# Head of a conditioned feed-forward kernel rebuilt: batch 0 among the weight blocks, the shift as row sums on VectorE, eight batches shifted in DRAM

## The chip, the cores and the metric

The kernel runs on one core of one Trainium2 chip. The metric is the device time of one execution in microseconds (us). Three runs of the kernel before gave 1199.55, 1199.6 and 1200.51 us, so a median of 1199.6 us.

## The reference

`x` has 128 batches of 128 channels by 1024 columns, all float32. Cut to what is computed:

```python
w, b = weights[subjects], bias[subjects]            # 8 subjects, one per batch
h = einsum('bct,bcd->bdt', x, w) + b[:, :, None]    # 128 x 1024 for a batch
mean, var = mean(h, -1), mean(square(h - mean), -1)
hn = (h - mean) * rsqrt(var + 1e-5) * ln_weight + ln_bias
out = x + einsum('bsk,ok->bso', hn, sign(weight)) * max(abs(weight)) * gamma + beta
```

`weight` is 1024 x 1024. The term that comes from `ln_bias`, plus `beta`, is the same for every row and batch: for each of the 1024 output columns one number, here called the shift. It is max|weight| * gamma * (row sum of sign(weight) * ln_bias) + beta.

## The kernel before, in words

The work is tiled by batch: one batch is one 128 x 1024 tile in each step. For batch b:

- SyncE (SP) loads x (`load`, L159) into one of four slots `xs`.
- ScalarE (ACT) sums the rows and subtracts the mean (`centre`, L220: `x_copy`, `x_mean_neg`, `xc`). Since the mean over the 1024 columns is taken out of x and of the bias, h needs no mean of its own.
- TensorE (PE) multiplies by the subject's 128 x 128 weights: `project` (L289), eight 128 x 128 matmuls into `h_ps`.
- VectorE (DVE) adds the bias (`take_h`, L385, gives `h`).
- ACT multiplies by `ln_weight` (eight instructions, `hw`), rounds it to a high part (`hi`) and squares h (`sq`).
- DVE subtracts to the low part (`low_part`, L404, gives `lo`), and sums the squares in groups (`sum_partitions`, L412). SP sends these sums through DRAM (`regroup_squares`, L168: `sq_dram`, `sq_own`), DVE adds them (`variance`, L423), GpSimd (POOL) makes `rstd` (L558).
- PE does the large product (`large_product`, L301): 32 matmuls of 512 columns, hi and lo against the turned signs `signT`, into one of two halves of `big_ps`.
- DVE scales it by `rstd` and `out_gain` (`scale_product`, L368), adds x (`add_x`, L376, gives `ys`), and has added the shift to x before (`shift_x`, L398). SP stores `ys`, and only then loads the x of batch b + 4 into the slot that has come free.

The order on each engine is written out by hand. PE does `project(i+1)`, then `large_product(i)`. ACT does `centre(i+2)`, then hw, hi, sq of batch i+1. DVE's window i (L495) is: scale(i-1), take_h(i+1), add_x(i-1), variance(i), shift_x(i+1), low_part(i+1), sum_partitions(i+1). An engine that waits holds back everything behind it. Below, LP(i) is the large product of batch i.

The head prepares the constants. The weight comes in eight blocks of 128 rows (`w_rows`). For each block ACT takes the sign (L261), PE turns it by eight transposes (L339), DVE keeps it in `signT` (`keep`, L430), and DVE takes the block's largest magnitude (`block_max`, L441). The maximum over the partitions is made by POOL (L548). The shift is made by PE as one more large product: `ln_bias` is spread into `hw[:, 1]`, split into hi and lo, multiplied (`large_product(-1, 1)`, L345), then scaled (L483) and added to beta (L487). `project(0)` stands inside that product.

## Time and profile before

| what | value |
|---|---|
| time of the profiled execution | 1200.54 us |
| its span on the core | 1198.8 us |
| PE busy | 1179.8 us, 98% of the span |
| weight loads of PE, beside it | 1011.7 us, 84% |
| DVE busy | 970.8 us, 81% |
| ACT busy | 901.7 us, 75% |
| POOL busy | 186.2 us, 16% |
| DMA | 141.22 MB, 118 GB/s over the span |

How to read it: the span is what lies between the first and the last instruction, 1.7 us less than the time of that execution. PE's share is near one, so nearly every microsecond is one of PE's; what the other engines do matters only where PE waits for them. PE's idle time stands almost wholly in the first 65 us and at the very end. The chain that ended last is 95% "issue" and tells little here, so the timelines of the engines are read instead.

### The profile page before, as it was taken

To read this page: it belongs to the slowest core of one execution; us is meant where nothing else is said; L and a number is where in the kernel's file an instruction comes from. 1 tells how busy PE (TensorE), PEld (TensorE's weight loads), DVE (VectorE), ACT (ScalarE), POOL (GpSimd) and SP (SyncE) were. 2 spreads that over 40 slices of the span, in tenths; PEclk is the share of its full clock that TensorE was granted. 3 is DMA by queue.
4 is the path that set the end of the run, shared out by engine and by line. 5 is a ranking of instruction groups with operands and counts; after the bars stand their busy time and mean duration, and the time that the engine had idled before them with its cause. 6 is when DMAs were issued, how large, how long until landed. Compare 5 with 4: busy or idle time off the path is not lost.

```text
span 1198.8 us, 21279 instructions
## 1 busy us (share of the span) xinstructions
PE 1179.8 (98%) x6240; PEld 1011.7 (84%) x6241; DVE 970.8 (81%) x1051; ACT 901.7 (75%) x1802; POOL 186.2 (16%) x137
## 2 busy tenths in 40 slices
PE   5999999999999999999999999999999999999998
PEld 4888888888888888888888888888888888888886
DVE  7888888878888878878878888887887888888786
ACT  6677877777777777777777777777777777777773
POOL 0011111111111111111111111111111111111111
PEclk8999999999999999999999999999999999999999
DMA  7143343343343333334334334333333433433342
GB/s 281 47 131 106 114 132 105 116 130 105 105 137 109 105 123 123 105 120 126 105 105 139 107 105 131 115 106 121 125 105 110 129 113 105 134 112 105 118 128 70
DMA packets 133884, 141.22 MB, mean 118 GB/s; under 512 B 98545, under 2 KB 99570, under 8 KB 133874
## 3 DMA queue, kind: packets, MB, share of 16 engines
q1 hardware_dynamic: 131792, 141.09, 37.6%
q10 hardware_dynamic: 2082, 0.01, 0.1%
q8 instruction: 5, 0.08, 0.0%
q14 instruction: 5, 0.04, 0.0%
HBM read 73.67 MB, written 67.37 MB: 118 GB/s over the span
## 4 chain that ended last, share of the span: by engine, by line
issue 95%; PE 1%; DVE 1%; DMA 1%; POOL 1%; POOLq 1%; ACT 0%; SPq 0%; DVEq 0%
POOL rstd L558 1%; PE big_ps L317 1%; DMA w_rows<-in_L_ffn_weight 1%; DVE signT L433 0%; PE h_ps L296 0%; POOLq L563 0%; POOLq L555 0%; ACT w_sign L261 0%; DMA sq_own<-sq_dram 0%; DVE scaled L531 0%; DMA sq_dram<-sq_group 0%; DVE ys L535 0%; DVE h L393 0%; SPq L177 0%; DVE lo L409 0%
## 5 line engine op out<-in xcount | busy, mean ns | idle before, releaser
L317 PE MATMUL big_ps<-signT,hi 128*128 128x512 f32 x2064 | 650.4, 396 | 4.6 <-DVE signT L433 2.5
L317 PE MATMUL big_ps<-signT,lo 128*128 128x512 f32 x2064 | 639.1, 390 | 0.0
L317 PEld LDWEIGHTS big_ps<-signT,lo 128*128 128x128 f32 x2064 | 387.7, 188 | 82.6
L317 PEld LDWEIGHTS big_ps<-signT,hi 128*128 128x128 f32 x2064 | 378.6, 188 | 78.2 <-issue 3.0
L247 ACT ACTIVATE hw<-h,lnw_t 128x128 f32<-128x128 f32 x1024 | 313.9, 389 | 75.9 <-DVE h L393 75.3
L558 POOL TENSOR_TENSOR rstd<-var_eps,neg_half 128x1 f32<-128x1 f32 x128 | 185.1, 1446 | 972.7 <-DVE var_eps L428 964.4
L224 ACT ACTIVATE x_copy<-xs 128x1024 f32<-128x1024 f32 x128 | 135.4, 1058 | 187.3 <-DMA xs<-in_x 187.3
L296 PEld LDWEIGHTS h_ps<-subj_w,xc 128*128 128x128 f32 x2048 | 250.0, 193 | 9.9
L296 PE MATMUL h_ps<-subj_w,xc 128*128 x2048 | 250.7, 276 | 0.0
L409 DVE TENSOR_TENSOR lo<-hw,hi 128x1024 fp32r<-128x1024 f32 x129 | 157.8, 1224 | 30.6 <-ACT hi L239 28.9
L373 DVE SCALAR_TENSOR_TENSOR scaled<-big_ps,rstd,out_gain 128x1024 f32<-128x1024 f32 x127 | 162.2, 1277 | 12.3 <-issue 10.6
L393 DVE TENSOR_TENSOR h<-h_ps,bias_dev 128x1024 f32<-128x1024 f32 x128 | 156.2, 1221 | 17.9 <-PE h_ps L296 17.1
L415 DVE TRANSPOSE_TENSOR_REDUCE sq_turn<-sq 128x32 f32<-128x1024 f32 x128 | 158.4, 1238 | 0.0
L401 DVE TENSOR_TENSOR xs<-xs,out_shift 128x1024 f32<-128x1024 f32 x128 | 155.5, 1216 | 0.0
L382 DVE TENSOR_TENSOR ys<-scaled,xs 128x1024 f32<-128x1024 f32 x127 | 154.5, 1216 | 0.0
L232 ACT ACTIVATE xc<-xs,x_mean_neg 128x1024 f32<-128x1024 f32 x128 | 147.5, 1153 | 6.5
L239 ACT ACTIVATE hi<-hw 128x1024 fp32r<-128x1024 f32 x129 | 137.1, 1062 | 4.1
L428 DVE TENSOR_REDUCE var_eps<-sq_own 128x1 f32<-128x5 f32 x128 | 20.2, 158 | 141.0 <-DMA sq_own<-sq_dram 141.0
L255 ACT ACTIVATE sq<-h 128x1024 f32<-128x1024 f32 x128 | 133.7, 1044 | 0.0
L420 DVE TENSOR_REDUCE sq_group<-sq_turn 128x4 f32<-128x32 f32 x128 | 27.0, 211 | 15.5
L227 ACT ACTIVATE x_mean_neg<-x_sum 128x1 f32<-128x1 f32 x128 | 26.0, 203 | 4.0
L224 ACT ACTIVATION_READ_ACCUMULATOR x_copy<-xs 128x1 f32 x128 | 23.8, 186 | 0.0
(26 smaller groups left out, 51.5 us busy)
## 6 DMA issues: line engine op xcount, KB each, us to landing
xs<-in_x SPq DMA_DIRECT2D x128, 512.0 KB, 3.9
out<-ys SPq DMA_DIRECT2D x127, 512.0 KB, 2.9
sq_own<-sq_dram SPq DMA_DIRECT2D x512, 0.5 KB, 2.0
w_rows<-in_L_ffn_weight SPq DMA_DIRECT2D x8, 512.0 KB, 8.1
sq_dram<-sq_group SPq DMA_DIRECT2D x128, 2.0 KB, 1.4
subj_w<-in_L_cond_weights SPq DMA_DIRECT2D x1, 512.0 KB, 12.8
bias_dev<-in_fside_8xS SPq DMA_DIRECT2D x1, 512.0 KB, 13.6
out_gain<-in_L_ffn_gamma SPq DMA_DIRECT2D x1, 512.0 KB, 8.7
```

Of the source, the lines that this page charges most:

```text
L224: nc.scalar.activation(x_copy[:], xs[:, u % UNROLL, :], ACT.Copy, accum_out=x_sum[:, par:par + 1]).then_inc(summed, 1)
L232: nc.scalar.activation(xc[:, par, :], xs[:, u % UNROLL, :], ACT.Identity, bias=x_mean_neg[:, par:par + 1]).then_inc(centred, 1)
L247: last = nc.scalar.activation(hw[:, par, k * P:(k + 1) * P], h[:, par, k * P:(k + 1) * P], ACT.Copy, scale=lnw_t[:, k:k + 1])
L296: last = nc.tensor.matmul(h_ps[:, k * P:(k + 1) * P], xc[:, par, k * P:(k + 1) * P], subj_w[:, bass.ds(s, 1), :].rearrange("c a d -> c (a ...
L317: return nc.tensor.matmul(big_ps[:, par, o:o + HALF], part[:, par, k * P:(k + 1) * P], signT[:, k, o:o + HALF], start=(k == 0 and part is hi),
L373: nc.vector.scalar_tensor_tensor(scaled[:], big_ps[:, par, :], rstd[:, par:par + 1], out_gain[:], ALU.mult, ALU.mult).then_inc(big_read, 1)
L382: nc.vector.tensor_tensor(ys[:, u % 2, :], scaled[:], xs[:, u % UNROLL, :], ALU.add)\
L393: nc.vector.tensor_tensor(h[:, par, :].rearrange("p (k d) -> p k d", k=K), h_ps[:].rearrange("p (k d) -> p k d", k=K), bias_dev[:, bass.ds ...
L401: nc.vector.tensor_tensor(xs[:, u % UNROLL, :], xs[:, u % UNROLL, :], out_shift[:], ALU.add).then_inc(shifted, 1)
L409: nc.vector.tensor_tensor(lo[:, par, :], hw[:, par, :], hi[:, par, :].bitcast(f32), ALU.subtract).then_inc(lo_done, 1)
L415: nc.vector.tensor_reduce(sq_turn[:], sq[:].rearrange("p (n d) -> p n d", d=Q), AX.X, ALU.add, apply_transpose=True).then_inc(sq_turned, 1)
L558: nc.gpsimd.tensor_tensor(rstd[:, par:par + 1], var_eps[:], neg_half[:], ALU.pow).then_inc(rstd_done, 1)
```

## The change

Head. SP loads two weight blocks, then x of batch 0, the subject weights and the bias, then the other six blocks. ACT and PE handle batch 0 among the sign and transpose steps. `hw` and `lo` of batch 0 are made by two POOL instructions. The first large product is that of batch 0, its first 512 columns ahead of the last 512, with `project(1)` inside it. The large product for the shift is gone.

Maximum over partitions. POOL's all-reduce is replaced by a trip through DRAM (`w_max_dram`, broadcast back to `w_max_rows`) and a DVE reduction.

Shift. `ln_b` is broadcast to all partitions (into a used weight block). DVE makes for each weight block one product with its row sum (`dot_with_lnb`), two at the end of each of the windows 2 to 5; `make_shift` ends it in column form. SP writes it to DRAM and broadcasts it to `out_shift`. Batches 0 to 7 are stored without the shift, and POOL later adds the shift to them in DRAM by eight accumulating DMAs. From batch 8 on `shift_x(i-1)` stands in DVE's window ahead of `add_x(i-1)`, where before `shift_x(i+1)` stood behind the variance.

The diff, cut to its core:

```diff
 (SP)
-            for j in range(K):
+            def load_weights(j):
                 sp.dma_start(w_rows[:, j, :], weight[j * P:(j + 1) * P, :]).then_inc(w_loaded[j], 16)
+            load_weights(0)
+            load_weights(1)
             load(0, 0)
             sp.dma_start(subj_w[:], cond_w...)
             sp.dma_start(bias_dev[:], bias...)
+            for j in range(2, K):
+                load_weights(j)
             load(1, 1)
             sp.dma_start(out_gain[:], gamma.partition_broadcast(P)).then_inc(gamma_loaded, 16)
-            sp.dma_start(out_shift[:], beta.partition_broadcast(P)).then_inc(beta_loaded, 16)
...
+            sp.wait_ge(w_max_step, 1)
+            sp.wait_ge(signed, 1)
+            sp.dma_start(lnb_row, ln_b.partition_broadcast(P)).then_inc(lnb_loaded, 16)
             regroup_squares(0, first=True)
+            sp.wait_ge(w_max_step, K + 1)
+            sp.dma_start(w_max_dram.rearrange("(p a) -> p a", a=1), w_max_row[:]).then_inc(w_max_put, 16)
+            sp.wait_ge(w_max_put, 16)
+            sp.dma_start(w_max_rows[:], w_max_dram.partition_broadcast(P)).then_inc(w_max_got, 16)
             regroup_squares(1)
+            for b in range(LATE):
+                turn_around(b, b % UNROLL)
+                if b == 5:
+                    sp.wait_ge(shift_step, 2)
+                    sp.dma_start(shift_dram.rearrange("(k p) -> p k", p=P), shift_col[:],
+                                 allow_slow_non_contiguous=True).then_inc(shift_put, 16)
+                if b == 6:
+                    sp.wait_ge(shift_put, 16)
+                    sp.dma_start(out_shift[:], shift_dram.partition_broadcast(P)).then_inc(shift_loaded, 16)
...
 (ACT)
+            sign(0)
+            sign(1)
             centre(0, 0, 1, False)
+            for j in range(2, 7):
+                sign(j)
+            high_part(0, 0, False)
+            sign(7)
             centre(1, 1, 1, False)
+            square(0, 0, first=True)
...
 (PE)
+            turn(0)
+            turn(1)
+            project(0, 0, first=True)
+            for j in range(2, K):
+                turn(j)
+            first_large_product()
-            large_product(-1, 1, False, with_projection_of_0=True)
...
 (DVE)
+            def dot_with_lnb(j):
+                dve.wait_ge(signed, K)
+                dve.wait_ge(lnb_loaded, 16)
+                if j:
+                    dve.wait_ge(lnb_step, j)
+                nc.vector.scalar_tensor_tensor(lnb_signed, w_sign[:, j, :], 1.0, lnb_row,
+                                               ALU.mult, ALU.mult, accum_out=lnb_dot[:, j:j + 1])\
+                  .then_inc(lnb_step, 1)
+            def finish(b, u, stores, late):
+                if late:
+                    shift_x(b, u)
+                add_x(b, u, stores, late)
...
-            def window(i, u, stores, steady):
+            def window(i, u, stores, late):
                 scale_product(i - 1, u - 1)
                 take_h(i + 1, u + 1, True)
-                add_x(i - 1, u - 1, stores)
+                finish(i - 1, u - 1, stores, late)
                 variance(i)
-                shift_x(i + 1, u + 1)
                 low_part(i + 1, (u + 1) % 2, True)
                 sum_partitions(i + 1)
+            for i in range(2, LATE + 1):
+                window(i, i, (i - 1) // 2 if i >= 3 else None, False)
+                if i <= 5:
+                    dot_with_lnb(2 * i - 4)
+                    dot_with_lnb(2 * i - 3)
+                if i == 5:
+                    make_shift()
...
 (POOL)
-            nc.gpsimd.partition_all_reduce(w_max_all[:], w_max_row[:], P, bass.bass_isa.ReduceOp.max)
+            nc.gpsimd.tensor_tensor(hw[:, 0, :]..., h[:, 0, :]..., lnw_t[:]...broadcast_to([P, K, P]),
+                                    ALU.mult).then_inc(hw_done, 1)
+            nc.gpsimd.tensor_tensor(lo[:, 0, :], hw[:, 0, :], hi[:, 0, :].bitcast(f32), ALU.subtract)
...
+            def shift_late(b):
+                pool.wait_ge(shift_loaded, 16)
+                pool.wait_ge(y_stored[b % 2], 16 * (b // 2 + 1))
+                pool.dma_start(out[b, :, :], out_shift[:], accum_op=ALU.add).then_inc(late_shifted, 16)
```

The order on DVE, first in the kernel before, its window 3 (the last one ahead of the loop), from the scaling of batch 2 on:

```order
L373 SCALAR_TENSOR_TENSOR scaled<-big_ps,rstd,out_gain 128x1024
L388 TENSOR_LOAD subj_id
L388 ISA x2
L393 ISA
L393 TENSOR_TENSOR h<-h_ps,bias_dev 128x1024
L382 TENSOR_TENSOR ys<-scaled,xs 128x1024
L428 TENSOR_REDUCE var_eps<-sq_own 128x1
L401 TENSOR_TENSOR xs<-xs,out_shift 128x1024
L409 TENSOR_TENSOR lo<-hw,hi 128x1024
L415 TENSOR_REDUCE sq_turn<-sq 128x32
L420 TENSOR_REDUCE sq_group<-sq_turn 128x4
```

The same window 3 in the changed kernel (its own line numbers; the fourth last row is `lo`, the last is the pair of products with `ln_bias`):

```order
L437 SCALAR_TENSOR_TENSOR scaled<-big_ps,rstd,out_gain 128x1024
L453 TENSOR_LOAD subj_id
L453 ISA x2
L458 ISA
L458 TENSOR_TENSOR h<-h_ps,bias_dev 128x1024
L447 TENSOR_TENSOR ys<-scaled,xs 128x1024
L495 TENSOR_REDUCE var_eps<-sq_own 128x1
L476 TENSOR_TENSOR lo<-hw,hi 128x1024
L482 TENSOR_REDUCE sq_turn<-sq 128x32
L487 TENSOR_REDUCE sq_group<-sq_turn 128x4
L556 SCALAR_TENSOR_TENSOR w_rows,lnb_dot<-w_sign,w_rows 128x1024 x2
```

The shift of x has left the window, and two 128 x 1024 products stand between the sums of one batch and the scaling and taking of the next. The same stretch inside the changed kernel's loop, which runs windows 9 to 124:

```order
L437 SCALAR_TENSOR_TENSOR scaled<-big_ps,rstd,out_gain 128x1024
L453 ISA
L453 TENSOR_LOAD subj_id
L453 ISA x2
L454 REGISTER_ALU
L458 ISA
L458 TENSOR_TENSOR h<-h_ps,bias_dev 128x1024
L466 TENSOR_TENSOR xs<-xs,out_shift 128x1024
L444 REGISTER_ALU
L447 TENSOR_TENSOR ys<-scaled,xs 128x1024
L492 REGISTER_ALU
L495 TENSOR_REDUCE var_eps<-sq_own 128x1
```

Here the shift of x (L466) stands ahead of `ys`, whose end lets SP store and load; before, it stood behind `var_eps`.

## Rows read from the trace of the kernel before

**Rows 1.** Timeline of PE, middle: start us, us, engine, line, operation
```profile
605.49 1.95 PE L296 MATMUL h_ps<-subj_w,xc 128*128 x16
...
614.56 1.95 PE L296 MATMUL h_ps<-subj_w,xc 128*128 x16
```

**Rows 2.** Timeline of PE, head, with [idle before it, and what ended it]
```profile
19.50 1.22 PE L317 MATMUL big_ps<-signT,hi 128*128 128x512 f32 x2 [2.47 <-DVE signT L433]
21.37 3.62 PE L296 MATMUL h_ps<-subj_w,xc 128*128 x16
...
33.00 0.71 PE L317 MATMUL big_ps<-signT,hi 128*128 128x512 f32 x2
...
52.85 0.70 PE L317 MATMUL big_ps<-signT,hi 128*128 128x512 f32 x2 [1.47 <-issue]
...
71.54 0.71 PE L317 MATMUL big_ps<-signT,hi 128*128 128x512 f32 x2
```

**Rows 3.** Timeline of ACT, head
```profile
15.29 1.06 ACT L261 ACTIVATE w_sign<-w_rows 128x1024 bf16<-128x1024 f32 x1 [0.32 <-DMA w_rows<-in_L_ffn_weight]
16.71 1.06 ACT L224 ACTIVATE x_copy<-xs 128x1024 f32<-128x1024 f32 x1 [0.36 <-DMA xs<-in_x]
```

**Rows 4.** Timeline of ACT, middle of the span
```profile
614.63 1.06 ACT L224 ACTIVATE x_copy<-xs 128x1024 f32<-128x1024 f32 x1 [1.29 <-DMA xs<-in_x]
...
616.12 1.15 ACT L232 ACTIVATE xc<-xs,x_mean_neg 128x1024 f32<-128x1024 f32 x1
617.95 2.45 ACT L247 ACTIVATE hw<-h,lnw_t 128x128 f32<-128x128 f32 x8 [0.67 <-DVE h L393]
620.43 1.06 ACT L239 ACTIVATE hi<-hw 128x1024 fp32r<-128x1024 f32 x1
```

**Rows 5.** Timeline of DVE, middle of the span
```profile
608.72 1.22 DVE L382 TENSOR_TENSOR ys<-scaled,xs 128x1024 f32<-128x1024 f32 x1
...
615.50 1.28 DVE L373 SCALAR_TENSOR_TENSOR scaled<-big_ps,rstd,out_gain 128x1024 f32<-128x1024 f32 x1 [0.36 <-issue]
616.70 1.22 DVE L393 TENSOR_TENSOR h<-h_ps,bias_dev 128x1024 f32<-128x1024 f32 x1
...
619.80 1.22 DVE L401 TENSOR_TENSOR xs<-xs,out_shift 128x1024 f32<-128x1024 f32 x1
621.52 1.23 DVE L409 TENSOR_TENSOR lo<-hw,hi 128x1024 fp32r<-128x1024 f32 x1 [0.51 <-ACT hi L239]
622.67 1.24 DVE L415 TRANSPOSE_TENSOR_REDUCE sq_turn<-sq 128x32 f32<-128x1024 f32 x1
...
624.15 1.28 DVE L373 SCALAR_TENSOR_TENSOR scaled<-big_ps,rstd,out_gain 128x1024 f32<-128x1024 f32 x1
```

**Rows 6.** Timeline of POOL, head
```profile
1.47 0.29 POOL L544 TENSOR_SCALAR_AFFINE_SELECT ident<-ident 128x128 bf16<-128x128 bf16 x1 [0.51 <-POOL ident L542]
```

**Rows 7.** PE in stretches of 1 us: stretch, length, busy (x), clock, DMA share, GB/s
```profile
25.00:26.00 1.00, 1.00 (x5) 0.96 0.13 37
```

**Rows 8.** Timeline of DVE, head
```profile
34.84 0.15 DVE L475 TENSOR_REDUCE w_max_row<-w_max 128x1 f32<-128x8 f32 x1
35.62 0.75 DVE L478 TENSOR_SCALAR out_gain<-out_gain,w_max_all 128x1024 f32<-128x1024 f32 x1 [0.62 <-POOL w_max_all L548]
...
49.20 1.22 DVE L382 TENSOR_TENSOR ys<-scaled,xs 128x1024 f32<-128x1024 f32 x1
```

**Rows 9.** Page, part 6: DMA issues, KB each, median us to landing
```profile
sq_own<-sq_dram SPq DMA_DIRECT2D x512, 0.5 KB, 2.0
...
sq_dram<-sq_group SPq DMA_DIRECT2D x128, 2.0 KB, 1.4
```

**Rows 10.** All instructions of the tile xs: its loads, issue to landing
```profile
DMA to landing us min/median/max: 3.6/3.9/12.5
```

**Rows 11.** Timeline of DVE, end of the span
```profile
1192.55 0.16 DVE L428 TENSOR_REDUCE var_eps<-sq_own 128x1 f32<-128x5 f32 x1 [2.18 <-DMA sq_own<-sq_dram]
1193.37 0.75 DVE L531 SCALAR_TENSOR_TENSOR scaled<-big_ps,rstd,out_gain 128x512 f32<-128x512 f32 x1 [0.66 <-POOL rstd L558]
```

More of the change, by code:

```diff
@@ L235, in high_part, with square, scale_and_square @@
             def high_part(b, par, steady):
+                act.wait_ge(hw_done, b + 1)
                 if steady:
-                    act.wait_ge(big_done, b)
+                    act.wait_ge(big_done, b - 1)
                 nc.scalar.activation(hi[:, par, :], hw[:, par, :], ACT.Copy).then_inc(hi_done, 1)
-            def scale_and_square(b, par, steady, first=False):
+            def square(b, par, first=False):
+                if not first:
+                    act.wait_ge(sq_turned, b)
+                nc.scalar.activation(sq[:], h[:, par, :], ACT.Square, scale=1.0 / math.sqrt(T))\
+                  .then_inc(squared, 1)
+            def scale_and_square(b, par, steady):
                 act.wait_ge(h_done, b + 1)
                 if steady:
-                    act.wait_ge(lo_done, b)
+                    act.wait_ge(lo_done, b - 1)
                 for k in range(K):
@@ L310, in large_product, with first_large_product @@
                             last = product_step(par, k, part, o)
-                    if k == 0 and with_projection_of_0:
-                        project(0, 0, first=True)
+                last.then_inc(big_done, 1)
+            def first_large_product():
+                pe.wait_ge(hi_done, 1)
+                pe.wait_ge(lo_done, 1)
+                for o in (0, HALF):
+                    pe.wait_ge(kept, 5 if o == 0 else K)
+                    for k in range(K):
+                        for part in (hi, lo):
+                            last = product_step(0, k, part, o)
+                        if o == 0 and k == 3:
+                            project(1, 1)
                 last.then_inc(big_done, 1)
@@ L333, in _, with turn @@
             pe.wait_ge(const_made, 3)
-            for j in range(K):
+            def turn(j):
                 pe.wait_ge(signed, j + 1)
@@ L374, in scale_product, with add_x @@
                                                out_gain[:], ALU.mult, ALU.mult).then_inc(big_read, 1)
[L376 to L379 removed]
+            def add_x(b, u, stores, late):
+                dve.wait_ge(big_read, b + 1)
+                if late:
+                    dve.wait_ge(shifted, b - (LATE - 1))
                 if stores is not None:
@@ L448, in _ @@
             block_max(0)
+            keep(0)
             block_max(1)
-            for j in range(K):
-                keep(j)
-                if j == 3:
-                    low_part(-1, 1, False)
+            keep(1)
             dve.wait_ge(bias_loaded, 16)
@@ L465, in _ @@
             block_max(2)
+            take_h(0, 0, False)
+            for j in range(2, K):
+                keep(j)
             block_max(3)
-            take_h(0, 0, False)
-            for j in range(4, 7):
-                block_max(j)
-            low_part(0, 0, False)
             sum_partitions(0, first=True)
+            block_max(4)
+            take_h(1, 1, False)
+            block_max(5)
+            block_max(6)
             block_max(7)
-            take_h(1, 1, False)
             dve.wait_ge(w_max_step, K)
@@ new lines, in dot_with_lnb, with make_shift @@
+            def dot_with_lnb(j):
[6 more added lines that the diff above has]
+                  .then_inc(lnb_step, 1)
+            def make_shift():
+                dve.wait_ge(columns_loaded, 32)
+                dve.wait_ge(lnb_step, K)
+                nc.vector.scalar_tensor_tensor(shift_col[:], lnb_dot[:], w_max_all[:, 0:1], gamma_col[:],
+                                               ALU.mult, ALU.mult).then_inc(shift_step, 1)
+                dve.wait_ge(shift_step, 1)
+                nc.vector.tensor_tensor(shift_col[:], shift_col[:], beta_col[:], ALU.add)\
+                  .then_inc(shift_step, 1)
@@ L496, in window @@
+            def finish(b, u, stores, late):
+                if late:
+                    shift_x(b, u)
+                add_x(b, u, stores, late)
+            take_h(2, 2, True)
+            make_gain()
+            scale_product(0, 0)
+            finish(0, 0, None, False)
+            variance(1)
+            low_part(2, 0, True)
+            sum_partitions(2)
+            def window(i, u, stores, late):
                 scale_product(i - 1, u - 1)
                 take_h(i + 1, u + 1, True)
-                if not steady and i == 1:
-                    shift_x(0, 0)
-                    shift_x(1, 1)
@@ L512, in _ @@
+            dve.wait_ge(shift_loaded, 16)
+            with dve.Fori(LATE // UNROLL, B // UNROLL - 1) as g:
+                for u in range(1, UNROLL + 1):
                     window(UNROLL * g + u, u, (UNROLL // 2) * g + (u - 1) // 2, True)
-            for u in range(UNROLL):
-                i = B - UNROLL + u
-                scale_product(i - 1, u - 1)
+            for i in range(B - UNROLL + 1, B):
+                scale_product(i - 1, i - 1)
                 if i + 1 < B:
-                    take_h(i + 1, u + 1, True)
-                add_x(i - 1, u - 1, (i - 1) // 2)
+                    take_h(i + 1, i + 1, True)
+                finish(i - 1, i - 1, (i - 1) // 2, True)
```

149 lines of the change are left out of this document (77 added, 72 removed).

## The prediction

> **What bounds the kernel now.** I read the busy shares first, then PE's timeline, then DVE's, ACT's and SP's beside it. In the middle PE starts a projection every 9.07 us and sits idle nowhere [rows 1]; this pace, 18.14 us for two batches, is the floor. So the change can win only where PE idles or does work that falls away: the head. There PE stands until 19.50, does the shift's large product with `project(0)` in it (3.62 us, at half clock, against 1.95 in the middle), starts LP(0) at 33.00, waits 1.47 us before LP(2) and starts LP(4) at 71.54 [rows 1, 2]. From there to LP(127) it hardly waits. I therefore work out when LP(7) starts in the changed kernel, and then whether the loop still keeps PE's pace.
>
> **LP(0).** Eight weight blocks and then x arrive in order, x 1.42 us behind the last block [rows 3]. In the new order x comes at about 8.4 and the last block, now behind x, the subject weights and the bias, at 15.29 + 3 x 1.42 = 19.6. Batch 0: `centre` 2.64 [rows 4], projection 3.62 at half clock, `h` 1.22: done at 16.2 with DVE's bias work. POOL then makes `hw`. No row shows such an operation on POOL. Bounds: 1.22, as DVE does such a pair [rows 5], and 0.29 for 128 columns times eight [rows 6], 2.3 us; I take 2.3, POOL's own row. `hi` stands behind the sign of block 6 and ends near 20.4, `lo` follows on POOL: 22.9, say 23.1. The last block's sign, transposes and copy took 19.50 - 15.29 = 4.2 us after its arrival [rows 2, 3], so `signT` is whole at 23.8, in time for the second half. LP(0) starts at 23.1 instead of 33.00.
>
> The Trainium skill, "GPSIMD Engine Reference", section 3.1, gives a two-input elementwise pass on GpSimd 1.96 times VectorE's time; from the 1.22 us of the row that is an estimate of 2.4 us, the upper of my bounds; with the lower one LP(0) would gain 1 us at most, since the weights arrive no earlier.
>
> **The clock.** PE starts on LP(0) after sparse work, as it did at 19.50, and the clock came back at 25.0 [rows 2, 7], 5.5 us later. I take the same 5.5 us at 1.2 instead of 2.4 GHz: 2.75 us lost (bounds 0 and 3.5). LP(0) with `project(1)` inside it costs 9.07 + 2.75 and ends at 35.0; before it ended at 33.00 + 7.37 = 40.37. So PE is 5.4 us ahead here.
>
> **The first y.** `project(1)` comes after eight matmuls of 0.47 us (21.37 - 19.50 for four [rows 2]): it runs from 26.8 to about 29.6. `h` of batch 1 is there at 30.9, three block maxima follow on DVE at 1.13 to 1.2 each, and `w_max_row` is done at 34.5 (before: 34.84 + 0.15 [rows 8]). The all-reduce was over 0.62 us later [rows 8]; now a trip through DRAM takes its place: 1.4 to write, 2.0 to read back [rows 9], issue and a short reduction 0.5, gain 0.75, scaling 1.20, adding x 1.22: first `ys` at 41.8 instead of 50.42. SP holds the maxima ahead of the squares of batch 1, which waits for nothing more: they come at 37. Behind that wait on DVE stands all of windows 1 and 2, but LP(1) and LP(2) have `lo` ready.
>
> **x of batch 4.** Only a stored `ys` frees its slot. From the end of `ys` to the start of `x_copy` pass 614.63 - 609.94 = 4.69 us [rows 4, 5]: 46.5. Then `centre` 2.64, `hw` 2.48, `hi` 1.06: `lo` of batch 3 runs from 52.8 to 54.0. PE gets to LP(3) at 35.0 + 18.14 + 1.70 = 54.9. PE is at its furthest ahead, with 0.9 us to spare.
>
> **The eight products with row sum.** The chain from one `lo` to the next is: `lo` to the sums 1.15, sums 1.48, scaling 1.20, `h` 1.22 + 0.03, `hw` 2.48, `hi` 1.10, in all 8.66 us [rows 4, 5], under PE's 9.07. A pair of products stands in it four times, between the sums and the scaling. No row has this operation with both inputs in SBUF; the nearest is the scaling, 1.28 [rows 5]; the fast one-input form took 0.75 [rows 8]. I take 1.28, 2.56 a pair (bounds 1.5 and 3.0). The chain is then 11.2 us against 9.07, and `lo` of batch 4 ends at 65.2, of batch 5 at 76.4, of 6 at 87.6, of 7 at 98.8, with `make_shift` 99.1. Before, LP(7) started at 71.54 + 3 x 9.07 = 98.75. All that the head won is given back: +0.3 us (bounds -5 and +3). DVE's busy time is not the limit here; where the pair stands is.
>
> The Trainium skill, "VectorE: DVE Perf Modes", section "Why `tensor_tensor` can't do 2×_2P or 4×", says that a second tensor input takes the read port that the fast modes need; by it the pair costs 2.56 and the +0.3 stands, without it the four pairs would cost 4 us less.
>
> **The late shifts.** Eight accumulating DMAs of 512 KB run beside the loads of windows 11 to 18. No row shows one. Below, 0: the queues are busy a third of the time. Above: each delays one load of x by a whole transfer of 1.42 us [rows 3], half of that per window, 5 us. I take 0.8, nearer to nothing, for POOL issues them behind `rstd`, when most of the load has passed.
>
> **The loop.** With `shift_x(i-1)` ahead of `add_x(i-1)`, `ys` ends 1.13 us later after the scaling. A second chain goes through it, two windows long: scaling 1.20, `h` 1.13, shift 1.13 (as long as its neighbours), `ys` 1.22, store, load and landing 4.69, `centre` of i+3 with the gap 2.69, `hw` of i+2 behind it on ACT 2.48, `hi` 1.06, gap 0.03, `lo` 1.15, sums 1.48 [rows 4, 5]: 18.26 us. Without the shift it was 17.13. PE needs 18.14. The chain thus passes PE's pace by 0.12 us in two windows. With the median landing, 3.9 instead of the 3.97 between load and `x_copy` of this instance [rows 10], by 0.05; with the shortest, 3.6, it stays below. Over 58 pairs that is 7.0 or 2.9 us, less 1.2 of lead that windows 6 to 8, free of products and shift, build up at 9.07 - 8.66 each: 5.8 or 1.7. I take 3.3 (bounds 0 and 10; each 0.1 us of landing is worth 5.8 us).
>
> **The tail.** `shift_x(127)` now stands between the variance (1192.55) and the first half's scaling (1193.37): 1192.62 + 1.22 puts the latter at 1193.9 [rows 11], +0.5 us on a part where DVE sets the end.
>
> **Sum.** 0.3 + 0.8 + 3.3 + 0.5 = +4.9 us on the profiled 1200.54, so 1205.4; that execution lay 0.94 above the median of the runs shown, so 1204.5.
>
> **The rivals.**
> A, my forecast: the chain through the load of x becomes the bound of the loop. 1204.5; its own range 1202 to 1209. Chance 0.44.
> B, not slower: it stays below PE's pace, because with the shift `ys` ends clear of the gathering of the squares and the load lands in under 3.85 us. Then the loop costs 0 and the sum is 0.3 + 0.8 + 0.5 = +1.6, near 1201; with the head 2 us better 1199. For it: the landing of 3.6 that occurs; against: the median. Decides at 18.14 us of chain. Chance 0.25, its range 1197.5 to 1202.
> C, faster: the products with row sum run at 0.75 us, since one input is bf16. Pair 1.5, chain 10.2, LP(7) at 94.9: -4 us, with a quiet loop 1196. Against: every two-input row takes 1.2 or more. Chance 0.13.
> D, slower still: the accumulating DMAs hold up x in each of their windows (+5 instead of 0.8), or the clock falls in PE's 2 us gaps among the products, which before happened only at an idle stretch of 2.47 us [rows 2]. 1209. Chance 0.18.
>
> **Numbers.** About 0.2%, 2.4 us, is what a measurement can tell from no change. Faster (under 1197.2): C 0.12, B 0.07: 0.19. Same (to 1202.0): B 0.17, A 0.06, C 0.01: 0.24. Slower: A 0.38, B 0.01, D 0.18: 0.57. The range runs from C's 1196.5 to beyond D's middle, 1210.
>
> **What would show it.** LP(0) near 23 and LP(3) near 55 show the head right; gaps of about 2 us on PE before LP(4) to LP(7), and LP(7) near 99, the products; a product with row sum under 1 us is C. In the loop: projections more than 9.07 us apart, with ACT's `x_copy` waiting for its DMA and `hw` following at once, is A; 9.07 throughout is B. Landings of x over 5 us near the accumulating DMAs are D. I am wrong if the first `ys` comes before 39, or if PE never waits for `lo` behind LP(3).

## The result and the profile after

| | before | after |
|---|---|---|
| median, us (runs) | 1199.57 (4) | 1246.47 (4) |
| lowest and highest, us | 1198.44, 1200.51 | 1245.08, 1247.70 |
| profiled span, us | 1198.8 | 1243.3 |
| PE busy | 98% | 96% |
| DVE busy | 81% | 78% |

The ratio is 1.039 (95% interval 1.0376 to 1.0404). The change makes the kernel slower by 46.9 us. The forecast was 1204.5 us with a range up to 1210: the direction was right, the size was far off. The traces below are of the profiled executions, 1200.54 and 1245.08 us; their spans differ by 44.5 us.

The page of the changed kernel, its parts 1, 4, 5 (a few groups; columns: busy us, mean ns of one, idle time before it and what ended it) and 6 (KB each, median us to landing):

```profile
PE 1189.8 (96%) x6208; PEld 1014.5 (82%) x6209; DVE 968.3 (78%) x1057; ACT 887.5 (71%) x1793; POOL 92.6 (7%) x146
...
DVE 28%; DMA 25%; ACT 20%; issue 19%; SPq 4%; DVEq 4%; PE 0%; ACTq 0%; POOL 0%; POOLq 0%
...
L265 ACT ACTIVATE x_copy<-xs 128x1024 f32<-128x1024 f32 x128 | 135.9, 1061 | 295.6 <-DMA xs<-in_x 295.6
...
L476 DVE TENSOR_TENSOR lo<-hw,hi 128x1024 fp32r<-128x1024 f32 x127 | 155.6, 1226 | 165.0 <-ACT hi L281 163.5
...
out<-out_shift POOLq DMA_DIRECT2D x8, 512.0 KB, 6.4
sq_dram<-sq_group SPq DMA_DIRECT2D x128, 2.0 KB, 1.4
```

The chain that ended last hardly touches PE: it goes through DVE, ACT and the DMAs. That is what a kernel looks like whose TensorE is nearly full (96%) and still does not set the time. The median of the squares' write is the same 1.4 us as before [rows 9]; medians hide what follows, since only some 20 of 128 windows are hit.

To find the places, I set the start of each projection of one trace against the other. A projection starts every 9.07 us where PE is the bound [rows 1], so each stretch shows its loss by itself (p9 is the projection of batch 9):

| start, us | p5 | p9 | p11 | p22 | p127 | end of span |
|---|---|---|---|---|---|---|
| before | 69.8 | 106.5 | 124.6 | 224.4 | 1177.1 | 1198.8 |
| after | 69.2 | 114.1 | 140.6 | 257.0 | 1219.9 | 1243.3 |
| lost so far | -0.6 | 7.6 | 16.0 | 32.6 | 42.8 | 44.5 |

Five costs stand behind this: the trip of the maxima and the products with row sum (to p9), the write of the shift's column (p9 to p11, 8.4 us), the late shifts (p11 to p22, 16.6 us), the loop (10.2 us), the tail (1.7 us).

**To 37 us everything goes as worked out.** POOL and PE of the changed kernel:

```profile
17.75 1.90 POOL L640 TENSOR_TENSOR hw<-h,lnw_t 128x1024 f32<-128x1024 f32 x1 [16.17 <-DVE h L458]
20.93 2.36 POOL L646 TENSOR_TENSOR lo<-hw,hi 128x1024 fp32r<-128x1024 f32 x1 [1.29 <-ACT hi L281]
```
```profile
23.40 0.76 PE L375 MATMUL big_ps<-signT,hi 128*128 128x512 f32 x1 [0.92 <-issue]
...
50.96 1.19 PE L375 MATMUL big_ps<-signT,hi 128*128 128x512 f32 x2 [5.79 <-DVE lo L476]
51.95 1.05 PE L375 MATMUL big_ps<-signT,lo 128*128 128x512 f32 x2
```

LP(0) starts at 23.40 (33.00 before [rows 2]). But LP(2) waits 5.79 us: its `lo` stands on DVE behind the first `ys`, which comes late (next part). And then its pairs of matmuls take 1.05 instead of 0.62 us. The granted clock of PE in stretches (length, busy, clock, DMA share, GB/s) shows why: 0.50, the lower level, after the idle stretch.

```profile
50.00:52.00 2.00, 1.04 (x3) 0.50 0.77 264
52.00:54.00 2.00, 2.00 (x6) 0.50 0.82 273
54.00:56.00 2.00, 2.00 (x10) 0.98 0.00 0
```

**The maxima.** SP's DMA issues, then DVE:

```profile
33.79 0.34 SPq L217 DMA_DIRECT2D w_max_dram<-w_max_row  x1
41.73 0.34 SPq L219 DMA_DIRECT2D w_max_rows<-w_max_dram  x1
```
```profile
45.93 0.29 DVE L543 TENSOR_REDUCE w_max_all<-w_max_rows 128x1 f32<-128x128 f32 x1 [7.64 <-DMA w_max_rows<-w_max_dram]
...
48.43 1.23 DVE L447 TENSOR_TENSOR ys<-scaled,xs 128x1024 f32<-128x1024 f32 x1
```

The read waits for nothing but the write. So the write of 128 values took 7.94 us, and the read 4.20. The first `ys` ends at 49.66, before at 50.42 [rows 8]: the new path to the first store is as slow as the old.

**The products with row sum**, DVE:

```profile
71.60 1.23 DVE L476 TENSOR_TENSOR lo<-hw,hi 128x1024 fp32r<-128x1024 f32 x1 [2.41 <-ACT hi L281]
...
75.50 1.23 DVE L556 SCALAR_TENSOR_TENSOR w_rows<-w_sign,w_rows 128x1024 f32<-128x1024 bf16 x1
76.65 0.08 DVE L556 DVE_READ_ACCUMULATOR w_rows<-w_sign,w_rows 128x1 f32 x1
...
82.67 1.23 DVE L476 TENSOR_TENSOR lo<-hw,hi 128x1024 fp32r<-128x1024 f32 x1 [2.41 <-ACT hi L281]
```

A product takes 1.23 + 0.08, a pair 2.5 us from first to next instruction, and `lo` comes every 11.07 us (worked out: 11.2). DVE stands idle 2.41 us before each `lo` although it has work: the chain through ACT sets the pace. In one of these windows the clock took its share too: PE waited 1.92 us before LP(4), its granted clock was 0.57 from 74 to 78 us, and the window was 12.88 us long. The waits of 1.74 and 2.33 us before LP(6) and LP(7) left it at 1.00.

**The write of the shift's column.** SP, ACT and DVE:

```profile
112.00 0.43 SPq L231 DMA_DIRECT2D shift_dram<-shift_col  x1
...
113.11 0.43 SPq L175 DMA_DIRECT2D xs<-in_x  x1
116.57 0.32 SPq L186 DMA_DIRECT2D sq_dram<-sq_group  x1
126.23 1.74 SPq L192 DMA_DIRECT2D sq_own<-sq_dram  x4
```
```profile
125.77 1.06 ACT L265 ACTIVATE x_copy<-xs 128x1024 f32<-128x1024 f32 x1 [10.94 <-DMA xs<-in_x]
```
```profile
129.22 0.16 DVE L495 TENSOR_REDUCE var_eps<-sq_own 128x1 f32<-128x5 f32 x1 [9.22 <-DMA sq_own<-sq_dram]
```

Behind this one DMA of 4 KB, in 1024 writes of 4 bytes, the load of x takes 12.66 us from issue to use, and the write of the squares 9.66 instead of 1.4 [rows 9]. ACT and DVE both run dry. SP reads the column back at 128.01, directly behind the reads of the squares, so its own wait for the write to land costs nothing here.

**The late shifts.** POOL and SP around one of the eight:

```profile
171.82 0.88 POOL L661 DMA_DIRECT2D out<-out_shift  x1
```
```profile
172.95 0.32 SPq L186 DMA_DIRECT2D sq_dram<-sq_group  x1
177.61 1.75 SPq L192 DMA_DIRECT2D sq_own<-sq_dram  x4
```

4.66 us from the write of the squares to their read, three times the usual. The stores and loads of x are not what grows: between 160 and 257 us their median landings are 2.9 and 3.8 us (2.9 and 3.9 before), while that of the squares' write is 4.7 (1.4 before).

**The loop**, where `x_copy` ends a wait for its DMA, `hw` follows the `xc` at once, and DVE waits for `hi`; before it was ACT that waited for `h` [rows 4]:

```profile
820.11 1.06 ACT L265 ACTIVATE x_copy<-xs 128x1024 f32<-128x1024 f32 x1 [2.45 <-DMA xs<-in_x]
...
821.52 1.16 ACT L273 ACTIVATE xc<-xs,x_mean_neg 128x1024 f32<-128x1024 f32 x1
822.58 2.44 ACT L296 ACTIVATE hw<-h,lnw_t 128x128 f32<-128x128 f32 x8
```
```profile
821.69 1.22 DVE L466 TENSOR_TENSOR xs<-xs,out_shift 128x1024 f32<-128x1024 f32 x1
822.95 1.23 DVE L447 TENSOR_TENSOR ys<-scaled,xs 128x1024 f32<-128x1024 f32 x1
...
826.14 1.23 DVE L476 TENSOR_TENSOR lo<-hw,hi 128x1024 fp32r<-128x1024 f32 x1 [1.90 <-ACT hi L281]
```

### The profile page after: what moved, and what is told of

Its sections match the earlier page's. It is cut to its first block, busy times and chain, and to the rows that moved or that the text cites. A ratio compares the mean times of both kernels' runs of the same rounds, so it can differ in the third digit from the quotient of the medians.

```text
span 1243.3 us, 21160 instructions
## 1 busy us (share of the span) xinstructions
PE 1189.8 (96%) x6208; PEld 1014.5 (82%) x6209; DVE 968.3 (78%) x1057; ACT 887.5 (71%) x1793; POOL 92.6 (7%) x146
## 4 chain that ended last, share of the span: by engine, by line
DVE 28%; DMA 25%; ACT 20%; issue 19%; SPq 4%; DVEq 4%; PE 0%; ACTq 0%; POOL 0%; POOLq 0%
DMA xs<-in_x 18%; ACT hw L296 12%; DVE lo L476 7%; DVE sq_turn L482 7%; DVE ys L447 5%; ACT hi L281 5%; DVE xs L466 5%; DMA sq_dram<-sq_group 4%; DVEq L453 2%; SPq L180 2%; DVE h L458 1%; ACT x_copy L265 1%; DMA sq_own<-sq_dram 1%; SPq L192 1%; DMA w_rows<-in_L_ffn_weight 1%
## 5 line engine op out<-in xcount | busy, mean ns | idle before, releaser
L375 PE MATMUL big_ps<-signT,hi 128*128 128x512 f32 x2048 | 649.5, 397 | 29.7 <-issue 17.2
L296 ACT ACTIVATE hw<-h,lnw_t 128x128 f32<-128x128 f32 x1016 | 310.0, 388 | 23.3 <-DVE h L458 22.5
L654 POOL TENSOR_TENSOR rstd<-var_eps,neg_half 128x1 f32<-128x1 f32 x128 | 80.7, 630 | 1127.0 <-DVE var_eps L495 1127.0
L447 DVE TENSOR_TENSOR ys<-scaled,xs 128x1024 f32<-128x1024 f32 x127 | 155.6, 1225 | 10.1
L466 DVE TENSOR_TENSOR xs<-xs,out_shift 128x1024 f32<-128x1024 f32 x120 | 145.9, 1216 | 0.0
```

The source lines that it names most:

```text
L296: last = nc.scalar.activation(hw[:, par, k * P:(k + 1) * P], h[:, par, k * P:(k + 1) * P], ACT.Copy, scale=lnw_t[:, k:k + 1])
L375: return nc.tensor.matmul(big_ps[:, par, o:o + HALF], part[:, par, k * P:(k + 1) * P], signT[:, k, o:o + HALF], start=(k == 0 and part is hi),
L447: nc.vector.tensor_tensor(ys[:, u % 2, :], scaled[:], xs[:, u % UNROLL, :], ALU.add)\
L466: nc.vector.tensor_tensor(xs[:, u % UNROLL, :], xs[:, u % UNROLL, :], out_shift[:], ALU.add).then_inc(shifted, 1)
```

## The experiments

The kernels ran on several chips, on which the kernel before took 1199.6 to 1211.1 us. So each is told by its ratio to the kernel before on the same chip, and by the projections of its own trace. The traces scatter: the changed kernel, the same run again and the four below that keep its head have p5 between 69.2 and 73.0 and p9 between 114.1 and 119.5. The changed kernel, run again, shows how far both can be trusted.

> The changed kernel itself, as the yardstick on this chip for the three beside it: a ratio of 1.03 to 1.04 to the kernel before. On the chip of the runs before this one the kernel before took 1211 us, since its small transfers landed in 2.3 instead of 2.0 us; if that is so again, this one is expected at 1250 to 1256.

Measured: 1.0385 (1.0364 to 1.0405), p9 115.1, p11 144.8, p22 258.4. The kernel before against itself:

> The kernel before itself, for its trace on this chip: within 0.3% of the runs beside it. If the chip is one of those where it takes 1204 to 1211 us, its projections lie more than 9.07 us apart somewhere and its sq_own lands in 2.3 us instead of 2.0.

Measured: 0.9997 (0.9987 to 1.0008), 1199.6 us, so what it says of a slower chip was not put to the test. Its trace has p5 at 69.1, p9 at 105.8, p22 at 223.7 and p127 at 1176.4.

### The maxima

Three ways to carry them. The all-reduce of before on POOL in place of the trip:

```
-  sp.dma_start(w_max_dram..., w_max_row[:]);  sp.dma_start(w_max_rows[:], w_max_dram.partition_broadcast(P))
+  nc.gpsimd.partition_all_reduce(w_max_all[:], w_max_row[:], P, bass.bass_isa.ReduceOp.max)
```

> The changed kernel, but with the maximum over partitions made by GpSimd's all-reduce instead of the trip through DRAM. If the trip (7.94 us for the write, 4.2 for the read) costs what stands between w_max_row and the first ys, the gain waits 1 us instead of 12.3; but rstd of batch 0 now stands behind the all-reduce, which in the kernel before held POOL for 8 us, so the first scaling is expected near 43 instead of 47.1 and the time about 4 us lower, near 1242. Rival (the lateness comes from what follows, the trip is hidden): within 1.5 us of 1246.5.

Measured: ratio 1.0322 (1.0302 to 1.0343), some 8 us below the changed kernel's 1.039, more than expected; p9 at 112.1, where the two kernels of this chip that keep the changed head (`b_no_late` and `d_no_shift_write` below) have 119.5 and 116.5. The first `ys` ends at 47.9, in these two at 52.8 and 51.5: far less is won than the 12 us of the trip. POOL shows why:

```profile
35.41 1.38 POOL L645 PARTITION_ALL_REDUCE w_max_all<-w_max_row  x1 [11.54 <-DVE w_max_row L532]
44.59 0.59 POOL L653 TENSOR_TENSOR rstd<-var_eps,neg_half 128x1 f32<-128x1 f32 x1 [7.80 <-issue]
```

The maxima are there at 36.8, but POOL's next operation, which the first scaling needs, starts only 7.80 us later, with nothing to wait for that the profile shows. In the kernel before, the same operation came 8.32 us late: the old path had its own stall.

Then four copies of each maximum, 16 bytes per partition in place of 4:

```
-  w_max_dram.rearrange("(p a) -> p a", a=1), w_max_row[:]      # [P, 1]
+  w_max_dram.rearrange("(p a) -> p a", a=4), w_max_row[:]      # [P, 4]
```

> The changed kernel, the block maximum written to DRAM as 16 bytes for each partition instead of 4, and read back as 2 KB rows. If many small writes into one stretch of 512 bytes come one after the other (128 writes into 512 bytes took 7.9 us; the sums of squares, 128 writes of 16 bytes over 2 KB, took 1.4), the write lands in 1.4 to 2.2 us and the first ys comes 4 to 6 us earlier; the kernel gains as much. Rival (every first write from SBUF to a new DRAM tensor takes that long, or the read-back does): under 1 us.

Measured: ratio 1.033 (1.0306 to 1.0354), 5.9 us less than the changed kernel beside it. SP's issues:

```profile
33.82 0.34 SPq L217 DMA_DIRECT2D w_max_dram<-w_max_row  x1
35.23 0.34 SPq L219 DMA_DIRECT2D w_max_rows<-w_max_dram  x1
```

The write takes 1.41 us instead of 7.94, and p9 comes at 109.8 instead of 115.1. Is it the size of the writes or how closely they lie? A third kernel writes 4 bytes each, 16 bytes apart:

```
+  w_max_dram.rearrange("(p a) -> p a", a=4)[:, 0:1], w_max_row[:]
```

> The changed kernel, the block maximum written as 4 bytes for each partition, but 16 bytes apart in DRAM (rows cleared earlier by a write of 16 bytes each), read back as 2 KB rows. 4 bytes side by side took 7.9 us, 16 bytes side by side 1.4. If the number of writes into one small stretch of DRAM sets it (32 instead of 128 into 512 bytes), it lands in 1.4 to 2.5 us; if the size of one write does, in 7 to 8 us again.

Measured: 1.42 us from write to read (34.69 to 36.11), p9 at 109.4. So 4 bytes are not slow as such: 128 of them packed into 512 bytes are, and the same 128 spread over 2 KB are not. In all seven traces with packed writes this write takes 7.8 to 8.9 us, in all five with spread ones 1.41 or 1.42. (Its whole time, ratio 1.0365, 1.0344 to 1.0385, was not as low as the kernel with 16 bytes; in its profiled execution the windows of the loop were 9.25 us, PE without a gap at a granted clock of 1.00, which I cannot explain.)

The Trainium skill, "DMA: Bandwidth & Descriptors", section "Specifications", says that a transfer under 512 bytes is done as a read-modify-write. Both fast variants also lie far below that size, at 1.41 and 1.42 us; so that alone does not give the 7.94.

### The products with row sum

The pair goes between the variance and `low_part`, where DVE stood idle 2.41 us:

```
   variance(i)
+  for j in dots:
+      dot_with_lnb(j)
   low_part(i + 1, (u + 1) % 2, True)
```

> The changed kernel with each pair of row-sum products moved from the end of its window to between the variance and low_part, where DVE stood idle for 2.4 us waiting for hi. If the place costs the time, lo follows lo by 9.1 to 9.3 us instead of 11.07 in windows 2 to 5 and the kernel takes 6 to 8 us less than the unchanged one beside it. Rival (DVE's load of work is what counts): less than 1.5 us.

Measured: ratio 1.0349 (1.0323 to 1.0374), 4.4 us less; the four windows took 10.47, 10.79, 10.06 and 9.07. Less than hoped. DVE:

```profile
69.87 0.16 DVE L495 TENSOR_REDUCE var_eps<-sq_own 128x1 f32<-128x5 f32 x1 [1.61 <-DMA sq_own<-sq_dram]
69.98 1.22 DVE L556 SCALAR_TENSOR_TENSOR w_rows<-w_sign,w_rows 128x1024 f32<-128x1024 bf16 x1
```

The pair has to follow the variance, which now waits itself for the squares, 1.4 to 3.3 us in the four windows: most of the idle time is spent before the pair can start, and the 2.5 us of the pair then stand ahead of `lo`.

### The write of the shift's column

```
-  sp.dma_start(shift_dram.rearrange("(k p) -> p k", p=P), shift_col[:], ...)
-  sp.dma_start(out_shift[:], shift_dram.partition_broadcast(P))
+  sp.dma_start(out_shift[:], beta.partition_broadcast(P))
```

> The changed kernel without the write of the shift column to DRAM; out_shift is loaded from beta instead, so the output is shifted by beta only. If the 1024 writes of 4 bytes hold up the store, the load of x and the squares behind them (12.7 us for that load), windows 8 and 9 come 9.1 to 9.5 apart and the time falls by 7 to 9 us, to about 1238. Rival (SP's waits in their place cost it, or the 512 KB broadcast does): less than 2 us.

Measured: ratio 1.0292 (1.0268 to 1.0317), some 12 us below the changed kernel's 1.039 where 7 to 9 were expected; from p9 to p11 18.1 us, which is 9.07 a window, against 29.7 in the changed kernel run again and 26.5 in its first trace. The 512 KB broadcast is still there, so this settles it: the write cost 8.4 to 11.6 us in these two windows. The window behind them, with the broadcast, took 10.63 us, in the two traces of the changed kernel 9.54 and 9.08; over all three the difference is 7.3 to 10.1.

### The late shifts

First without them:

```
-  if LATE + 3 <= b < 2 * LATE + 3:
-      shift_late(b - (LATE + 3))
```

> The changed kernel without its eight accumulating DMAs; the output rows of batches 0 to 7 then lack the shift. If they are what makes projections 15 to 22 come 10.2 to 13.5 us apart, these come 9.1 to 9.3 apart and the time falls by 15 to 17 us, to about 1230. Rival (the queue is still recovering from the small writes, the accumulating DMAs are innocent): less than 4 us.

Measured: ratio 1.0237 (1.0203 to 1.0271). From p11 to p22 99.8 us, that is 9.07 a window, where the changed kernel took 116.4. With the additions gone, so is the whole loss of this stage. Then plain copies of the same size, by the same queue, into another tensor:

```
-  pool.dma_start(out[b, :, :], out_shift[:], accum_op=ALU.add)
+  pool.dma_start(scratch[b, :, :], out_shift[:])
```

> The changed kernel, its eight accumulating DMAs replaced by plain copies of the same 512 KB into another DRAM tensor, issued by GpSimd at the same places; batches 0 to 7 then lack the shift. An accumulating packet of 4096 bytes kept a DMA engine busy for 328 ns against 160 for a plain one, and the 16-byte packets of the squares stood behind them. If that queueing is the cost, the copies cost half: windows 11 to 21 sum to 7 to 9 us over 9.07 each instead of 16.6, and the kernel gains about 8. Rival 1 (the software queue as such holds up the small packets): no gain. Rival 2 (reading and writing back the same rows is what hurts): a gain of all 16.

Measured: ratio 1.0298 (1.0274 to 1.0323), 11.2 us less; p11 to p22 103.0 us, 3.2 over PE's pace, where the accumulating form had 13.8 on this chip. DMA queues in one stretch of 8 us with one of them in flight, of the changed kernel and of this one (packets, MB, share of 16 engines):

```profile
q0 software_dynamic: 144, 0.52, 42.1%
```
```profile
q0 software_dynamic: 144, 0.52, 16.2%
```

A packet takes on the mean 0.421 x 16 x 8 us / 144 = 374 ns where it adds and 144 ns where it copies. Of the 144, 128 carry a row of 4096 bytes and 16 carry 4 bytes; by the packets' own records in the two traces a row takes 411 ns on the mean (median 328) where it adds and 160 (159) where it copies. Spread evenly over 16 engines, 128 rows are eight each: an estimate of 3.3 us of adding or 1.3 of copying on each engine. The median landing of the squares' write between 160 and 257 us is 4.7 us with the additions, 3.1 with the copies, 1.4 before, so it grows by 3.3 and 1.7. This fits small packets that stand behind the row of large ones. What the adding itself does beside taking longer was not separated. More was won than the half that was expected, presumably since the shorter delay mostly fits into what a window has to spare. Over eleven windows of the stage (168 to 257 us), the waits (us in total, times, longest), changed kernel and plain copies:

```profile
DVE var_eps L495 <- DMA sq_own<-sq_dram: 24.9, 9, 4.1
```
```profile
DVE var_eps L496 <- DMA sq_own<-sq_dram: 11.6, 8, 2.2
```

The Trainium skill, "DMA: Bandwidth & Descriptors", section "Issuing engines are not separate DMA queues", says that DMAs issued by any engine run on the same 16 DMA engines and interleave there. The trace agrees: POOL's transfer lengthened SP's write from 1.4 to 4.66 us.

### The loop

The shift moved alone, in the kernel before, so that it stands ahead of `add_x`:

```
+  shift_x(i - 1, u - 1)
   add_x(i - 1, u - 1, stores)
   variance(i)
-  shift_x(i + 1, u + 1)
```

> The kernel before, with one edit: shift_x(i-1) ahead of add_x(i-1) instead of shift_x(i+1) behind the variance. If the chain through the load of x (18.29 us for two windows from the changed kernel's rows, against PE's 18.14) sets the loop's pace, two windows take 18.3 and the kernel 9 to 11 us longer, near 1210. Rival (the loop of the changed kernel is slow from something its head leaves behind): within 1 us of 1199.6.

Measured: ratio 1.0125 (1.0106 to 1.0144), some 15 us, more than expected; p22 to p127 971.2 us. Between 300 and 1100 us `lo` waits 104.3 us for `hi`, in the kernel before 21.2. This was the slowest of the chips, and the kernel before has no trace there; the three others of this chip with the new order took 966.8 to 968.4 us from p22 to p127. The reverse, the shift of the changed kernel put back behind the variance from window 9 on:

```
-  finish(i - 1, u - 1, stores, late)          # shift_x(i-1), add_x(i-1)
+  add_x(i - 1, u - 1, stores, late)
   variance(i)
+  if late:
+      shift_x(i + 1, u + 1)
```

> The changed kernel with shift_x(i+1) back behind the variance from window 9 on, all else as changed. If the chain through the load of x costs the loop 10 to 15 us, projections from the 23rd on lie 9.07 apart (952 us for 105 windows instead of 963 to 968) and the kernel gains 9 to 14 us against a ratio of 1.0385. Rival (the order among these instructions is not what slows the loop): no gain.

Measured: ratio 1.0255 (1.0237 to 1.0272), against 1.0385: some 15.6 us less, a little above what was expected. Its loop takes 953.3 us, PE's pace. The waits between 300 and 1100 us, changed kernel and this one:

```profile
ACT x_copy L265 <- DMA xs<-in_x: 187.8, 87, 2.8
DVE lo L476 <- ACT hi L281: 120.8, 87, 2.3
```
```profile
ACT x_copy L265 <- DMA xs<-in_x: 128.4, 89, 2.5
...
DVE lo L476 <- ACT hi L281: 22.8, 52, 0.7
```

The order of one instruction of 1.22 us makes and unmakes the wait of `lo`.

### All together, and the late shifts in pieces

The first combination had 16-byte maxima, the pair in the gap, the shift in its old place, the shift's column spread by eight matmuls instead of through DRAM, and one late shift in every fourth window:

```
+  nc.tensor.matmul(shift_ps[:, k * P:(k + 1) * P], shift_col[:, k:k + 1].broadcast_to([P, P]), ident32[:], ...)
+  if b >= 12 and b % 4 == 2:
+      shift_late((b - 12) // 4)
```

> The changed kernel with all four costs taken out: maximum written as 16 bytes, row-sum products ahead of low_part, shift_x back behind the variance, the shift column spread by eight PE matmuls against an identity (1.7 us of PE) instead of the trip through DRAM, and the eight accumulating DMAs one in four windows. By the stages: the kernel before reaches its 10th projection at 106.5; the changed one at 114.1, less 5.9 and 4.6 it is 103.6; then 1.7 for the matmuls and at most 4 for the accumulating DMAs. 1196 to 1201 on a chip where before takes 1199.6, ratio 0.997 to 1.001. If the four costs are not the whole story: a ratio over 1.004.

Measured: ratio 1.0145 (1.0122 to 1.0168): a miss. Its p9 stands at 105.6, 0.2 ahead of the kernel before on this chip, its p127 at 1196.8, 20.4 behind. Seven of the eight additions cost 1 to 5 us each, one nothing. SP beside one of them:

```profile
248.35 0.32 SPq L189 DMA_DIRECT2D sq_dram<-sq_group  x1
253.40 1.74 SPq L195 DMA_DIRECT2D sq_own<-sq_dram  x4
```

The spacing did nothing, since the harm is done within one window: the squares stand 5.05 us behind the row of adding packets, `lo` is late with them, and PE waits 2.97 us and falls to its lower clock. Then two kernels: this one without the additions, and this one with each addition cut into eight, one of 64 KB in each of 64 windows:

```
-  pool.dma_start(out[b, :, :], out_shift[:], accum_op=ALU.add)
+  rows = slice(part * 16, part * 16 + 16)
+  pool.dma_start(out[b, rows, :], out_shift[rows, :], accum_op=ALU.add)
```

> The combined version without its eight accumulating DMAs: the shift of the first eight batches is left out of the output. In the combined version the projections stand at 96.5 and 105.6 us (eighth and ninth; the kernel before: 106.5 for the ninth) and at 1196.8 for the last (before: 1177.1), and every one of the eight additions in DRAM goes with 1 to 5 us of waiting. If these additions are the whole of the rest (my theory), all windows from the ninth projection on are 9.07 apart, the last projection is near 1176, and the time 0.997 to 1.0 of before. Rival: the new head costs what remains in some other way (the shift is ready too late, the clock): then windows over 9.1 us stay between the ninth and the twenty-second projection, and the ratio is 1.003 or more.

Measured: ratio 1.0025 (1.0014 to 1.0035), p22 227.8, p127 1180.5. From p9 on all windows are 9.07, as the theory had it, but for two of 9.6 behind p11; from p9 to p127 it takes 1071.6 us, 19.6 less than with the additions. So the additions are the whole of the rest behind p9. The ratio is above the theory's 1.0 and near the rival's: p9 came at 108.9 here, 2 to 3 us behind the kernel before, with the head that had it at 105.6 in the first combination. Why it scatters so is open.

> The combined version with each addition in DRAM cut into eight of 64 KB (16 rows of 4096 bytes), one in each of 64 windows in place of one of 512 KB in every fourth window; nothing is left out. In the combined version the 16-byte packets of the squares took 5.05 us from the put's issue to the read's issue in a window with a whole addition. Theory (they stand behind a row of 8 accumulating packets on each DMA queue engine, 328 ns each, and wait for all of these): with one such packet per engine the put takes at most about 0.3 to 0.7 us longer, within the 0.6 to 1 us that a window has to spare, so windows stay at 9.07 and the ratio is 0.998 to 1.002. Rival (an accumulating DMA costs a fixed time of its own, whatever its size, for instance by its issue on GpSimd of 0.9 us beside the reciprocal root, or by a start of its own): 64 of them cost as much each as eight did, 1 to 5 us in each of 64 windows: ratio 1.04 or more.

Measured: ratio 1.0018 (1.0009 to 1.0027), nothing left out: slower than before by some 2 us, and clear of noise. Every window from p13 to p127 is 9.07. POOL and SP of one with a piece:

```profile
251.56 0.77 POOL L677 DMA_DIRECT2D out<-out_shift  x1
```
```profile
253.83 0.32 SPq L189 DMA_DIRECT2D sq_dram<-sq_group  x1
255.23 1.74 SPq L195 DMA_DIRECT2D sq_own<-sq_dram  x4
```

1.40 us again from write to read. 64 accumulating DMAs cost nothing where eight of the same total size cost 16.6 us in the changed kernel and 19.6 in the first combination. The rows of 4096 bytes even took longer each, 510 ns on the mean. So the cost is the length of one uninterrupted row of adding packets, not their number or their issue.

The kernel in pieces is still not faster than before. Against the two traces of the kernel before (both of other chips) its lead is 5.3 to 5.5 us at p3, 6.8 to 7.2 at p4, 2.1 to 2.8 at p5, 0 to 0.7 at p8, and -1.1 to -0.4 from p13 to p127. The window after p4 takes 14.00 us. ACT, DVE and PE:

```profile
54.70 1.06 ACT L277 ACTIVATE hi<-hw 128x1024 fp32r<-128x1024 f32 x1
```
```profile
54.14 0.16 DVE L499 TENSOR_REDUCE var_eps<-sq_own 128x1 f32<-128x5 f32 x1 [3.78 <-DMA sq_own<-sq_dram]
...
56.74 1.22 DVE L480 TENSOR_TENSOR lo<-hw,hi 128x1024 fp32r<-128x1024 f32 x1
```
```profile
58.07 0.70 PE L371 MATMUL big_ps<-signT,hi 128*128 128x512 f32 x2 [3.09 <-issue]
```

PE waits 3.09 us, until `lo` is done at 57.96, and the rest of the window's loss goes with the lower clock (0.50 from 60 to 62 us). Two things hold up this `lo`. `hi` is done only at 55.76, at the end of ACT's chain behind the load of x. And the pair of products, moved into the gap, stands from 54.23 to 56.74 behind the late variance: `lo` starts 1.0 us later than `hi` would let it. The window after p7 takes 11.54, of which 1.78 are the eight matmuls that spread the shift. So the lead of the head is real, 7 us in this trace, but it is spent before p13. I did not find a version that beats the kernel before.

## Why the prediction was wrong, step by step

- **LP(0), the clock.** Nearly right: LP(0) began at 23.40 (23.1), its end at 34.14 (35.0), `w_max_row` done at 33.76 (34.5). PE came back to its higher clock at about 26.8, some 3.4 us after the start of LP(0) instead of the 5.5 taken; that is the 1 us by which LP(0) was shorter. POOL's pair took 1.90 and 2.36 us against 2.3 taken. The estimate of 2.4 us from the Trainium skill, "GPSIMD Engine Reference", section 3.1, fits the second; the first took 1.56 times VectorE's 1.22.
- **The first y.** Here is the first step that failed, the term "1.4 to write, 2.0 to read back". It took both prices from DMAs of other shapes: the squares write 16 bytes per partition, the maxima 4, packed. The write took 7.94, the read to its use 4.20, so the first `ys` came at 49.66 instead of 41.8 (its own terms add up to 41.6), and LP(3) at 61.87 instead of 54.9. With it failed the sentence that LP(1) and LP(2) have `lo` ready: LP(2) waited 5.79 us for it, and went on at the lower clock. The bounds of the head, -5 to +3, had no upper end for this trip at all.
- **The products.** Right: `lo` every 11.07 us (11.2). LP(7) started at 106.68 instead of 99.1, and that 7.6 is nearly all the 7.0 of LP(3) handed on. The head's term came out at +7.6 instead of +0.3. Rival C (0.75 us a product) is refuted by the 1.23. What rival D said of the clock came true once, before LP(4).
- **The write of the shift's column** was not in the sum. I had costed the DMA of the maxima and passed over the one with 1024 writes. It cost 8.4 us in the first trace.
- **The late shifts** were taken at 0.8, bounds 0 to 5 (eight times half of 1.42 is 5.7): measured 16.6. Both the price and the upper bound looked at the load of x alone. The transfer that suffers is the squares' small write, which stands in every window's chain, and an adding row of 4096 bytes takes 411 ns against 160 for a copying one. Rival D named these DMAs, but through landings of x over 5 us, and at 5 us in all; the landings of x stayed at 3.6 to 5.1 us there.
- **The loop.** The mechanism of rival A is shown: `x_copy` waits for its DMA, `hw` follows at once, and the experiments both ways turn it on and off. The term was 3.3 and came out at 10.2 (p22 to p127). The two-window chain was worked out at 18.26; two windows took 18.34 on the mean from p22 to p127. The step that was off is shift to `ys`, put at 1.13 and measured at 1.25 to 1.36 (821.69 to 822.95 above is 1.26). The likely reason is that `ys` needs the shifted `xs`, while `h` and the shift, which start 1.13 apart, do not need each other; no run tried this by itself. Also the lead of 1.2 us that was subtracted was no longer there.
- **The tail.** +1.7 instead of +0.5. The first half's scaling starts 1.74 us after the last variance, before 0.82, so 0.9 and not 0.5; the rest is lost ahead of it, where PE waits 1.02 us before LP(127) instead of 0.28.

In sum: 7.6 + 8.4 + 16.6 + 10.2 + 1.7 = 44.5, against 4.9. Four fifths of the miss of 39.6 us are three DMAs: the maxima, priced by DMAs of another shape, the column, not priced at all, and the additions, priced without a row. That the direction was right is in part luck: the mechanism that it was forecast by, the loop, gave 10.2 of the 44.5 us. The test given for being wrong did not fire, since the first `ys` came long after 39 and PE did wait for `lo`; I had not set a limit on the other side, which was the one to watch. The sign for a right head, LP(3) near 55, was missed by 7 us.

Open: why the head of the version in pieces loses its lead after p4 is read from its trace alone (the squares' write stands 4.0 us behind a store and a load there, `hi` comes late, the pair stands ahead of `lo`) and was not tried apart. Why the shift moved alone and the shift moved back, both some 15 us, exceed the stage's 10.2 + 1.7 stays open too; the second took 111.5 us from p11 to p22, against 116.4 and 113.6 in the two traces of the changed kernel, so a part lies there.

## What to carry to other kernels

Price a DMA by one of the same shape, not by one of the same bytes: count its writes and how closely they lie, and when no row shows it, let the upper bound be wide. When a bulk transfer is added beside a loop, look for the smallest transfer that stands in every turn's chain; cut the bulk so that each piece fits into that chain's slack. A lead won in the head is worth only what the slowest later chain lets through.

## What the runs showed of the hardware that I had not expected

- 128 writes of 4 bytes into one stretch of 512 bytes took 7.94 us (7.8 to 8.9 in seven traces); 128 of 16 bytes, or of 4 bytes 16 bytes apart, 1.41 and 1.42.
- 1024 writes of 4 bytes held up the packets behind them: a load of x took 12.66 us to its use, a write of 2 KB 9.66.
- An accumulating packet of 4096 bytes took 411 ns on the mean (median 328), a plain one from the same queue 160. A row of eight to an engine delayed another queue's write of 2 KB by 3.3 us; the same bytes in pieces of 64 KB did not delay it.
- After the all-reduce on POOL the next operation there started 7.80 us late. The time of one tiny POOL operation (`rstd`) was 1.46 us in the median of the kernel before and 0.55 in that of the changed one, for no reason that a run shows.
- The row sum of a DVE product adds one instruction of 0.08 us.
